# Loading and normalizing the second half of the next block earlier, in a buffer of its own

## The diff under test

The second sub of x gets the SCBC slice (called XS1) in place of T1. The old `emit_A_chain` is split into `emit_A_stats` (load and statistics) and `emit_A_zt` (ScalarE's T2 and Z). For the next block, load and statistics of s = 1 are now emitted right behind stage A's s = 0, before `emit_down(1)`, the load gated by `m11_pe`; ScalarE's part for s = 1 is emitted behind the transposes of s = 0 and before the output tail of the feed-forward part. In block 0 the load of s = 1 waits for the prologue's reduction of `w_state` and no longer for T1's readers.

```diff
+        XS1 = SCBC
-        def emit_A_chain(b, s, defer_x1gen):
+        def emit_A_stats(b, s, x1_gate=()):
+            XB = T1 if s == 0 else XS1
...
                 else:
-                    pr.wait(sy, "sync", CM[f"x1g{b}_0"])
-                    pr.wait(sy, "sync", CM[f"zx{b}_0"])
+                    for mk in x1_gate:
+                        pr.wait(sy, "sync", mk)
                 CM[f"x{b}_{s}"] = pr.dma(
                     sy, "sync", "ql",
-                    T1[:, :], x_in[b, s].rearrange("p tt d -> p (tt d)"))
+                    XB[:, :], x_in[b, s].rearrange("p tt d -> p (tt d)"))
...
+        def emit_A_zt(b, s):
+            XB = T1 if s == 0 else XS1
...
-            if s == 1:
-                reg_free["T1"] = [CM[f"x1g{b}_{s}"], CM[f"zx{b}_{s}"]]
...
-            emit_A_chain(b, 1, defer_x1gen=False)
+            emit_A_chain(b, 1, defer_x1gen=False,
+                         x1_gate=[CM["wms"], CM["wsum"]])
...
             if b + 1 < n_blocks:
-                emit_A_chain(b + 1, 0, defer_x1gen=True)
+                emit_A_stats(b + 1, 0)
+                emit_A_zt(b + 1, 0)
+                emit_A_stats(b + 1, 1, x1_gate=[m11_pe])
                 emit_X1gen(b + 1, 0)
             d1base = emit_down(1, h1)
             ffno1 = emit_fev4(1, d1base)
...
                 emit_A_tail_sub(b + 1, 0, pending_xn[0])
+                emit_A_zt(b + 1, 1)
             emit_ffn_tail(1, ffno1)
             reg_free["M1"] = [pr.mark("pe")]
             if b + 1 < n_blocks:
-                emit_A_chain(b + 1, 1, defer_x1gen=True)
                 emit_X1gen(b + 1, 1)
                 emit_A_tail_sub(b + 1, 1, pending_xn[1])
...
             reg_free["SCBC"] = [endpe, enddve]
+            if b + 1 < n_blocks:
+                reg_free["SCBC"].append(CM[f"zx{b + 1}_1"])
```

More of the change, by code:

```diff
@@ L468, in fv @@
                     dv.bn_stats(BN6A[:, g * 12:g * 12 + 6],
-                                T1[:, tau * 1024:tau * 1024 + 512])
+                                XB[:, tau * 1024:tau * 1024 + 512])
                     ins = dv.bn_stats(BN6A[:, g * 12 + 6:g * 12 + 12],
-                                      T1[:, tau * 1024 + 512:(tau + 1) * 1024])
+                                      XB[:, tau * 1024 + 512:(tau + 1) * 1024])
                 m0 = pr.inc(ins, "dve", 1)
@@ L521, in fzt @@
                         T2[:, tau * 1024:(tau + 1) * 1024],
-                        T1[:, tau * 1024:(tau + 1) * 1024], AF.Identity,
+                        XB[:, tau * 1024:(tau + 1) * 1024], AF.Identity,
                         scale=AC[:, s * 4 + tau:s * 4 + tau + 1],
@@ L538, in emit_A_chain @@
             reg_free["T2"] = [CM[f"t1{b}_{s}"]]
+        def emit_A_chain(b, s, defer_x1gen, x1_gate=()):
+            emit_A_stats(b, s, x1_gate)
+            emit_A_zt(b, s)
             if not defer_x1gen:
@@ L552, in fg @@
                     ins = dv.tensor_scalar(X1[:, g * 1024:(g + 1) * 1024],
-                                           T1[:, tau * 1024:(tau + 1) * 1024],
+                                           XB[:, tau * 1024:(tau + 1) * 1024],
                                            rp1, nb, ALU.mult, ALU.add)
```

## What the kernel has to compute

```python
z  = LN(x)
xn = LN(z)*norm1_w + norm1_b
gate, gate_gate = split(xn @ gate_w + gate_b)        # 1024 x 2048, both through silu
u  = (xn*gate) @ state_w + state_b
Bm = gate_gate @ state_w + state_b
delta = softplus(mean(xn @ state_w + state_b))
y  = scan(h = exp(-delta)*h + delta*Bm*u)            # along the sequence
r  = z + y @ out_w + out_b
x  = x + r + gelu(LN2(r) @ mlp_w1 + b1) @ mlp_w2 + b2    # hidden width 4096
out = x + (silu(LN(x) @ wg.T) * (LN(x) @ wu.T)) @ wd.T   # hidden width 3072
```

## The kernel as it stood

| | |
|---|---|
| timed runs | 6664.2 and 7292.55 us |
| profiled execution | 6659.39 us, span 6657.5 us |
| spans of the 8 cores | 6622.1 to 6657.5 us, granted TensorE clock 0.928 to 0.931 |
| busy | PE 83%, VectorE 31%, ScalarE 24% |
| chain that ended last | PE 76%, DVE 9%, issue 5%, ACT 5%, DMA 3% |
| load of down weights, REG<-s_fd, 768 KB | 4.7 us from issue to landing (median) |
| load of gate weights, M1R<-s_gate, 4096 KB | 12.3 us (median) |
| PE waiting for the gate weights | 4.9 us in all, once |

### Profiler output for the unedited kernel

The page is one execution under the profiler, slowest core; times in us unless marked ns, Lnnn a source line. Parts: engine busy times, 40 slices in busy tenths (PEclk is TensorE's granted clock), DMA queues, the critical chain, the costliest instruction groups (busy, mean ns, idle before and its releaser), DMA issues.

```text
span 6657.5 us, 70675 instructions; the slowest of 8 cores (6622.1 to 6657.5 us)
## 1 busy us (share of the span) xinstructions
PE 5539.0 (83%) x25312; PEld 2636.1 (40%) x25792; DVE 2040.6 (31%) x3693; ACT 1630.0 (24%) x2176; POOL 13.1 (0%) x28
## 2 busy tenths in 40 slices
PE   0669897898978987799878998779987898978989
PEld 0234443444434443344433444334443344433444
DVE  1241332413334134322334223342232513324132
ACT  1222123321233112332132221322114221233211
POOL 0000000000000000000000000000000000000000
PEclk9779998999989999899988999889998899989999
DMA  9991352123502245122441224311342113511234
GB/s 136 141 154 57 117 158 73 76 83 111 181 32 89 80 126 174 40 87 77 129 150 64 76 86 130 139 64 64 112 141 101 76 53 121 158 73 76 76 117 149
DMA packets 162374, 690.50 MB, mean 104 GB/s; under 512 B 19122, under 2 KB 19251, under 8 KB 133940
## 3 DMA queue, kind: packets, MB, share of 16 engines
q1 hardware_dynamic: 158260, 608.37, 27.6%
q0 software_dynamic: 3776, 77.60, 6.8%
HBM read 696.38 MB, written 77.59 MB: 116 GB/s over the span
## 4 chain that ended last, share of the span: by engine, by line
PE 76%; DVE 9%; issue 5%; ACT 5%; DMA 3%; another core or an unknown queue 1%; DVEq 0%; ACTq 0%; SPq 0%; POOL 0%; POOLq 0%
PE pb L351 29%; PE pb L952 13%; PE pb L1128 10%; PE pb L1140 10%; PE pb L1223 8%; PE pb L404 3%; PE pb L431 2%; DMA REG<-s_fd 1%; DVE REG L763 1%; PE pb L696 1%; ACT TTR L520 1%; DVE X L815 1%; DMA M1R<-s_outp 1%; ACT REG L531 1%
## 5 line engine op out<-in xcount | busy, mean ns | idle before, releaser
L952 PE MATMUL pb<-M1R,TTR 128*128 128x512 bf16 x4016 | 883.9, 379 | 13.6 <-ACT M1R L368 8.7
L351 PE MATMUL pb<-FMB,REG 128*128 128x512 bf16 x4000 | 881.5, 380 | 7.9 <-PE pb L431 2.9
L351 PE MATMUL pb<-REG,M1R 128*128 128x512 bf16 x3008 | 699.0, 393 | 177.2 <-DVE REG L769 122.7
L1128 PE MATMUL pb<-FMB,REG 128*128 128x512 bf16 x3008 | 722.7, 380 | 13.1 <-DVE FMB L1076 9.8
L1223 PE MATMUL pb<-M1R,REG 128*128 128x512 bf16 x3008 | 679.6, 385 | 64.8 <-ACT REG L1240 42.8
L1140 PE MATMUL pb<-FMB,REG 128*128 128x512 bf16 x3008 | 719.9, 379 | 3.9 <-DMA REG<-s_fu 0.6
L1172 DVE TENSOR_SCALAR REG<-pb 128x512 f32<-128x512 f32 x384 | 265.7, 692 | 1090.3 <-PE pb L1140 1090.3
L952 PEld LDWEIGHTS pb<-M1R,TTR 128*128 128x128 bf16 x4096 | 400.5, 98 | 494.0 <-issue 15.5
L351 PEld LDWEIGHTS pb<-FMB,REG 128*128 128x128 bf16 x4096 | 401.1, 98 | 484.7 <-issue 6.7
L968 DVE TENSOR_SCALAR TTR<-pb,CB_M 128x512 f32<-128x512 f32 x128 | 96.1, 751 | 1571.6 <-PE pb L952 1571.6
L404 PE MATMUL pb<-IDF,TTR 128*128 128x128 f32 x1024 | 202.8, 355 | 449.4 <-ACT TTR L520 344.3
(11 more groups left out here) (103 smaller groups left out, 3165.8 us busy)
## 6 DMA issues: line engine op xcount, KB each, us to landing
TTR<-s_mlp SPq DMA_DIRECT2D x128, 1024.0 KB, 4.6
REG<-s_fg SPq DMA_DIRECT2D x384, 256.0 KB, 2.8
REG<-s_fu SPq DMA_DIRECT2D x384, 256.0 KB, 2.7
REG<-s_fd SPq DMA_DIRECT2D x128, 768.0 KB, 4.7
TTR<-x_in SPq DMA_DIRECT2D x16, 2048.0 KB, 9.9
M1R<-s_gate SPq DMA_DIRECT2D x8, 4096.0 KB, 12.3
REG<-s_mlp SPq DMA_DIRECT2D x16, 2048.0 KB, 12.2
REG<-s_mlp SPq DMA_DIRECT2D x8, 4096.0 KB
```

The source lines that it names most:

```text
L351: ins = t.matmul(psum[bank][:, 0:512], wsb[:, w_tile(m, k) * P:(w_tile(m, k) + 1) * P], rhs_fn(s, k), start=(k == 0), stop=(k == n_k - 1))
L952: ins = t.matmul(psum[bank][:, 0:512], A_RING[:, slot + k * P:slot + (k + 1) * P], M1[:, k * 512:(k + 1) * 512], start=(k == 0), stop=(k = ...
L1128: ins = t.matmul(psum[bg][:, 0:512], W_BIG[:, sg_slot + k * P:sg_slot + (k + 1) * P], FMB[:, k * 1024 + s * 512: k * 1024 + (s + 1) * 512] ...
```

## On the chip

Faster: a run takes 2.5% less time than it did.

The changed kernel is faster: the ratio of its time to that of the kernel before is 0.9752, with a 95% interval from 0.9692 to 0.9812. It took 6486.39, 6490.19 and 6517.29 us; the kernel before took 6662.04 and 6664.2 us. The means are 165 us apart. All times in this document leave out the executions in which one die was slower at a lower granted clock, and since cores 0 to 3 of the changed kernel's profiled execution were in that state, every reading of it is from cores 4 to 7, whose spans are 6452.1 to 6480.0 us at a granted clock of 0.939 to 0.942 (before: 0.928 to 0.931).

The account below looks back on a forecast made before the run. The prediction took TensorE to bound the kernel, with idle waits at block boundaries. It summed 7 x (21 - 5) = 112 us and about 10 us in block 0: 6659 - 122 gives 6537 us, range 6480 to 6605 us.

Parts of the forecast that it names:

- The removed wait: At each of the seven block boundaries, TensorE's 21.66 us idle wait for T2 of the second sub shrinks by about 21 us.
- the net loss of about 5 us a boundary: In the down product, first weights up to 12 us late behind two x loads, less 6.37 us of replaced ScalarE wait.
- the late weights take the place of another wait in the same product: In the down product, 6.37 us of the stall for weights replace the later wait for ScalarE's evictions.
- The start: In block 0, the second sub's load no longer waits for T1, gate weights may issue earlier: only about 10 us gained.
- The strongest way to the other side: At each boundary, a slower queue brings down weights almost 30 us late, using up the gain: about 6680 us; no separate chance.

## Afterwards

### Why the prediction was right in its direction and short in its size

**What made the kernel faster.** At each of the seven block boundaries TensorE had waited 21.66 us (first boundary, core 6) for the normalized second sub of the next block, because VectorE's 15 us chain of statistics was queued behind the additions of the feed-forward part's output tail. The change runs this chain under the down product, and the wait is 0.72 us. With this alone, and block 0 as it was, the kernel took 6505.93 to 6508.48 us against 6659.56 to 6662.58 us, a gain of 154 us where the whole change brings 165 us. The change in block 0 is worth less: alone it brought the kernel to 6632.7 us, 28 us less.

**The removed wait was right.** The prediction said that about 21 us of waiting would go at each boundary, as ScalarE could write T2 right behind its evictions of the first sub. The trace has 20.9 us (21.66 to 0.72). ScalarE was in fact not idle between the two subs: the last eviction ends at 981.50 us, and the table load begins at 981.52 us.

**The step that failed is the net loss of about 5 us a boundary.** The prediction expected the first down weights up to 12 us late, behind two loads of x, and took off 6.37 us for a wait for ScalarE that this would replace. The 12 us were mis-sized. They came from adding medians from issue to landing, 9.9 + 9.9 + 4.7 us, as if each transfer began when the one before had landed. In the changed kernel the two loads of x, issued 0.48 us apart, land 8.4 and 12.6 us after their issues (medians on core 6), so the second comes 4.7 us after the first and not 9.9. The down product starts 15.0 to 17.5 us after the first x load is issued (cores 4 to 7, first boundary), where the sum of medians gives 24.5, and PE waits 0.85 to 3.46 us for the weights. With the boundaries changed alone it waited 2.7 to 6.8 us there, on eight cores.

The sizes in the page before already pointed to this: 768 KB land in 4.7 us and 4096 KB in 12.3 us, so 3328 KB more cost only 7.6 us. On a line through the two, the 4864 KB of two x loads and one load of down weights take an estimated 4.7 + 4096 x 7.6/3328 = 14.1 us. That is 1 to 3 us less than the changed kernel needed, and up to 6 us less than with the boundaries changed alone (15.9 to 20.0 us), but nearer than 24.5. The Trainium skill, "DMA: Bandwidth & Descriptors", section "Anatomy of one DMA — SWDGE (gpsimd) path", splits a transfer in the same manner, into about 2 us that do not depend on its size, and its bytes at 436 GB/s; that fit is for loads issued by GpSimd, and the line through the two sizes here, for loads issued by SyncE, is by estimate 2.9 us and about 450 GB/s, so the two agree in form and roughly in size.

That the late weights take the place of another wait in the same product was right, and it went further than the prediction said. From before to after, the waits for down weights rose from 15.3 to 25.2 us over the whole span, and those for ScalarE's evictions fell from 42.7 to 23.4 us. The stretch from the first output tail to the T2 transposes went from 59.0 to 57.6 us in the mean. So the term was not -5 but +1.4 us a boundary; why ScalarE's part fell by more than the weights' part rose was not tried. When the second load was put behind the first two loads of down weights, the first wait went to zero, the third load was late instead, and the kernel took 6485.8 us, about as before. In all, a boundary gained 107.6 - 84.8 = 22.8 us, where 16 had been forecast: 160 us by this reading and 154 us by the times, not 112.

**The start was mis-sized too.** The prediction allowed 10 us, from PE's wait of 4.9 us for the gate weights. Changed alone, block 0 gave 28 us; on top of the boundaries it gave 9 us by the means. The 4.9 us were the wrong wait to look at. PE's waits for T2 on core 6 of the kernel before are 344.3 us, a number that the prediction used, of which the first wait takes 126.6 and the seven boundaries 151.6; the 66 us that are left are a second wait in block 0, 65.14 us for T2 of the second sub. Its load stood behind T1's readers until 131 us, and the gate weights behind it in the queue. With both issued at 89 us, that wait is 6.97 us and the gate product begins 45.7 us earlier on core 6. Much of the removed wait does not reach the end: the gate weights are used 86 us after their issue on core 6, where such a load takes 12.3 us in the median, and the DMA engines' busy share there is 0.96 to 1.06.

**The strongest way to the other side did not come.** Down weights almost 30 us late would have eaten the gain; the longest wait for them anywhere was 3.7 us on cores 4 to 7 of the changed kernel, and 6.8 us with the boundaries changed alone.

**The outcome against the odds.** Both mis-sized terms point the same way: 165 us were gained where 122 were forecast. The times, 6486 to 6517 us, are inside the stated range of 6480 to 6605 us but near its lower end. The prediction gave its highest chance, 0.54, to a time within 2%; the ratio came out at 0.975, with an interval that just includes 0.98.

### What to carry to other kernels

Times from issue to landing are not to be added for loads that stand behind each other in one queue: take two sizes from the page, draw the line through them, and read the sum of the bytes from it, as a lower end (here 14.1 us, with 15 to 20 us measured, and 24.5 us by adding). When a group of waits is split into its longest and the repeated ones, account for what is left over: here it was 66 us in block 0. Where TensorE waits for an engine that was busy with something else, look first at the order of that engine's work: here, the order of emission on VectorE brought two thirds of the boundaries' gain with no new buffer, and the buffer brought the rest. A short wait for a load tells nothing of how early that load could have been; look for what stands ahead of it in its queue and for what that waits on.

### What the runs showed that was not expected

The wait did not vanish, another took its place. Behind the first eight T2 transposes PE waits 5.44 us (4.57 before), as ScalarE first writes Z (4.62 us) and loads a table (1.28 us) before it evicts. The shorter wait ahead of it leaves those eight transposes at 1.06 us, where after the idle 21.66 us they had taken 1.94 us; they are done sooner, and wait for the same event. The 0.88 us saved there brought nothing. The granted clock was 0.57 over the idle 21.7 us and 0.52 over the transposes behind it before the change, and 0.72 over the same transposes after it. The gate product that follows gained nothing from that: 250 of its matmuls take 55.20 us on core 6 in both kernels.

ScalarE's table load is 1.28 us in all the rows, and the first activation starts within 0.02 us of its end (981.52 + 1.28 = 982.80, start at 982.81). The Trainium skill, "ScalarE: Activation LUTs", section "What ACT_TABLE_LOAD costs", has the same 1283 ns and about 1380 ns of drain beside it; the load alone agrees with the trace. The drain does not show behind the load, nor ahead of it here, where the last eviction ends at 981.50 us.

How much the start yields differs between cores and executions more than any boundary does: the first output tail begins between 911.3 and 935.0 us on four cores of one execution of the changed kernel, while the stretch from there to the gate product varies by 3.1 us on the same cores (83.5 to 86.6 us). Part of it can be seen in one wait of PE in the output product of block 0, which begins when the output weights are issued and whose releaser the profile does not show: it went from 49.7 to 30.0 us on core 6, where the first output tail begins 41.9 us earlier, and from 41.6 to 55.3 us on core 7, where it begins 5.9 us earlier. Why the cores differ there was not tried.
